# T and T + H in PSUM in place, H0 in four buffers, b2 copied later, and another order of the start

## The diff under test

T is written in place into y in PSUM (`scale`), and the tensor T goes. A new function `add_h` adds H0 to it there, half by half, and `result` adds that to R, which now holds X + beta alone; the addition of H0 to R inside `powers` stays for the last block only. H0 lies in four buffers instead of three. In ScalarE's step, both copies of b2 stand in the second half: that for c = 0 behind the copies of hi, that for c = 1 at the end; they wait for the result that has read y. The slot tables of blocks 3 to 10 are made ahead of those of the other blocks, before VectorE's first step, and the first half of H0 of the second block is made before ScalarE's first step. The waits that `pace` puts before the gathers are others.

```diff
@@ -17,6 +17,7 @@
 HALF = TILES // 2
 BLOCK = P * TILES
 RING = 3
+H_RING = 4
 X_RING = 6
 X_AHEAD = 4
 EPS = 1e-5
@@ -70,6 +71,10 @@
         return self.ring(RING)
 
     @property
+    def hj(self):
+        return self.ring(H_RING)
+
+    @property
     def xj(self):
         return self.ring(X_RING)
 
@@ -105,7 +110,7 @@
     EC = -(-edges // P)
     FULL = edges // EC
     REST = edges - FULL * EC
-    FIRST_BLOCKS = 3
+    FIRST_BLOCKS, SECOND_BLOCKS = 3, 11
     SMALLS = 11
     assert all((place + LAG_DVE_RANK) % BATCH == BATCH - 1 for place in DVE_RANKS)
     assert FULL % 16 and FULL > 16 and REST
@@ -191,7 +196,7 @@
         betas = sb("betas", [P, D], F32)
 
         X = [sb(f"X{j}", [P, TILES, D], F32) for j in range(X_RING)]
-        H0 = [sb(f"H0{j}", [P, TILES, D], F32) for j in range(RING)]
+        H0 = [sb(f"H0{j}", [P, TILES, D], F32) for j in range(H_RING)]
         R = [sb(f"R{j}", [P, TILES, D], F32) for j in range(RING)]
         G = [sb(f"G{j}", [P, TILES, D], F32) for j in range(RING)]
         HOT = [sb(f"HOT{j}", [P, TILES, P], F32) for j in range(RING)]
@@ -199,7 +204,6 @@
         hi = [sb(f"hi{c}", [P, 2, HALF * P], F32R) for c in range(2)]
         lo = [sb(f"lo{c}", [P, 2, HALF * P], F32R) for c in range(2)]
         S = [sb(f"S{c}", [P, 2, HALF * P], F32) for c in range(2)]
-        T = [sb(f"T{c}", [P, HALF, D], F32) for c in range(2)]
         stats = [sb(f"stat{i}", [P, TILES, 6], F32) for i in range(2)]
         msum = sb("msum", [P, TILES], F32)
         mdif = sb("mdif", [P, TILES], F32)
@@ -245,7 +249,8 @@
         hi_done, lo_done = sem("hi_done"), sem("lo_done")
         pre_done, silu_done, y_done = sem("pre_done"), sem("silu_done"), sem("y_done")
         squares_done, biased = sem("squares_done"), sem("biased")
-        xb_done, r_done, t_done, out_done = sem("xb_done"), sem("r_done"), sem("t_done"), sem("out_done")
+        xb_done, r_done, t_done = sem("xb_done"), sem("r_done"), sem("t_done")
+        h_added, out_done = sem("h_added"), sem("out_done")
         pool_passed, way_known, gathered_anew = sem("pool_passed"), sem("way_known"), sem("gathered_anew")
 
         def run_blocks(step):
@@ -380,26 +385,26 @@
             def pace(b, c, k):
 
                 if c == 0 and k == 0:
+                    at_least(pool, xb_done, b.number())
+                elif c == 0 and k == 1:
                     at_least(pool, lo_done, b.half(1, 1, 1))
-                elif c == 0 and k == 1:
-                    at_least(pool, t_done, b.plus(-2).half(0, 1, 1))
-                elif c == 0 and k == 2:
-                    at_least(pool, out_done, b.plus(-2).half(0, 1, 1))
                 elif c == 0:
-                    at_least(pool, lo_done, b.plus(1).half(0, 1, 1))
+                    at_least(pool, t_done, b.plus(-2).half(k - 2, 1, 1))
                 elif k == 0:
+                    at_least(pool, h_added, b.plus(-2).half(1, 1, 1))
+                elif k == 1:
+                    at_least(pool, out_done, b.plus(-2).half(1, 1, 1))
+                elif k == 2:
                     at_least(pool, hot_done, b.number(1, 3))
-                elif k == 1:
-                    at_least(pool, small, b.plus(2).number(SMALLS, 7))
-                elif k == 2:
-                    at_least(pool, xb_done, b.number(1, 1))
                 else:
-                    at_least(pool, r_done, b.number(1, 1))
+                    at_least(pool, small, b.plus(2).number(SMALLS, 6))
 
             def gather(b, c, source, limit, pacer=None, signal=None):
 
                 if b.is_number(FIRST_BLOCKS) and c == 0:
                     pool.wait_ge(slots_ready, 2)
+                if b.is_number(SECOND_BLOCKS) and c == 0:
+                    pool.wait_ge(slots_ready, 3)
                 at_least(pool, agg_done, b.half(0, 1, 2 - 2 * RING))
                 for t in range(c * HALF, (c + 1) * HALF):
                     if pacer is not None:
@@ -486,10 +491,10 @@
             def normalise(b, c):
 
                 act.wait_ge(powers_done, b.number(1, 1))
-                at_least(act, turn_done, b.half(c, 1, 1 - 2 * RING))
-                at_least(act, r_done, b.number(1, 1 - RING))
+                at_least(act, turn_done, b.half(c, 1, 1 - 2 * H_RING))
+                at_least(act, h_added, b.half(1, 1, 1 - 2 * H_RING))
                 for t in range(c * HALF, (c + 1) * HALF):
-                    done = nc.scalar.activation(H0[b.j][:, t, :], X[b.xj][:, t, :], ACT.Relu,
+                    done = nc.scalar.activation(H0[b.hj][:, t, :], X[b.xj][:, t, :], ACT.Relu,
                                                 bias=shift[b.j][:, t:t + 1], scale=rstd[b.j][:, t:t + 1])
                 done.then_inc(h0_done, 1)
 
@@ -511,8 +516,8 @@
                 if b.is_number(0) and c == 0:
                     act.wait_ge(w2c_ready, 1)
                 if b.is_number(1) and c == 0:
-                    act.wait_ge(slots_ready, 2)
-                at_least(act, t_done, b.half(c, 1, -3))
+                    act.wait_ge(slots_ready, 3)
+                at_least(act, out_done, b.half(c, 1, -3))
                 nc.scalar.copy(y[2 * b.ring(2) + c][:].rearrange("p (t d) -> p t d", d=D),
                                b2c[:].unsqueeze(1).to_broadcast([P, HALF, D])).then_inc(biased, 1)
 
@@ -529,6 +534,7 @@
             for c in range(2):
                 normalise(Block(0), c)
             split_high(Block(0), 0)
+            normalise(Block(1), 0)
 
             def step(b):
                 for c in range(2):
@@ -538,13 +544,16 @@
                         silu(b, c)
                     if ahead.exists(NB):
                         split_high(ahead, 1 - c)
+                    if c:
+                        bias(b, 0)
                     if not b.is_number(0):
                         squares(b.plus(-1), c)
-                    if b.plus(1).exists(NB):
+                    if b.plus(1).exists(NB) and not first:
                         normalise(b.plus(1), c)
                     if not first:
                         silu(b, c)
-                    bias(b, c)
+                    if c:
+                        bias(b, 1)
 
             run_blocks(step)
             for c in range(2):
@@ -606,7 +615,7 @@
                 at_least(pe, hi_done, b.half(c))
                 at_least(pe, lo_done, b.half(c))
                 for t in range(HALF):
-                    done = nc.tensor.transpose(za[:, 0, t * P:(t + 1) * P], H0[b.j][:, c * HALF + t, :], ident[:])
+                    done = nc.tensor.transpose(za[:, 0, t * P:(t + 1) * P], H0[b.hj][:, c * HALF + t, :], ident[:])
                 done.then_inc(turn_done, 1)
 
             def sum_edges(b, c):
@@ -738,11 +747,11 @@
                     if b.plus(-2).exists(NB):
                         if place == TILES + 1:
                             x_plus_beta(b.plus(-2))
-                        if place == TILES + 2:
+                        if place == TILES + 2 and b.plus(-2).is_number(NB - 1):
                             residual(b.plus(-2))
                     if b.is_number(NB + 2):
                         if place == 2:
-                            scale(Block(NB - 2), 1)
+                            result(Block(NB - 2), 0)
                         if place == 4:
                             result(Block(NB - 2), 1)
                     dve.wait_ge(small, b.number(SMALLS, count[0]))
@@ -887,6 +896,8 @@
             def one_hots(b):
                 if b.is_number(FIRST_BLOCKS):
                     dve.wait_ge(slots_ready, 2)
+                if b.is_number(SECOND_BLOCKS):
+                    dve.wait_ge(slots_ready, 3)
                 at_least(dve, agg_done, b.half(0, 1, 2 - 2 * RING))
                 nc.vector.tensor_tensor(
                     out=HOT[b.j][:],
@@ -904,7 +915,14 @@
 
                 dve.wait_ge(xb_done, b.number(1, 1))
                 dve.wait_ge(h0_done, b.half(1, 1, 1))
-                nc.vector.tensor_tensor(out=R[b.j][:], in0=H0[b.j][:], in1=R[b.j][:], op=ALU.add).then_inc(r_done, 1)
+                nc.vector.tensor_tensor(out=R[b.j][:], in0=H0[b.hj][:], in1=R[b.j][:], op=ALU.add).then_inc(r_done, 1)
+
+            def add_h(b, c):
+
+                dve.wait_ge(t_done, b.half(c, 1, 1))
+                place = y[2 * b.ring(2) + c][:].rearrange("p (t d) -> p t d", d=D)
+                nc.vector.tensor_tensor(out=place, in0=place, in1=H0[b.hj][:, c * HALF:(c + 1) * HALF, :],
+                                        op=ALU.add).then_inc(h_added, 1)
 
             def scale(b, c):
 
@@ -912,16 +930,21 @@
                 for t in range(HALF):
                     n = TILES + c * HALF + t
                     done = nc.vector.scalar_tensor_tensor(
-                        out=T[c][:, t, :], in0=y[2 * b.ring(2) + c][:, t * D:(t + 1) * D],
+                        out=y[2 * b.ring(2) + c][:, t * D:(t + 1) * D], in0=y[2 * b.ring(2) + c][:, t * D:(t + 1) * D],
```

(22 more changed lines are left out.)

## The computation

```python
# x (50000, 128), src and dst (25000), edge_attr (25000, 128), W1 (256, 256), W2 (256, 128), all float32
h = jnp.maximum(_layernorm(x), 0.0)                # the kernel's H0
agg = segment_sum(edge_attr, src, 50000)           # edge rows summed by node
z = jnp.concatenate([h, agg], axis=-1)
z = silu(z @ W1 + b1)
z = z @ W2 + b2
z = (z - mean(z)) * rsqrt(var(z) + 1e-5) * gamma + beta
return x + (z + h)
```

## Where the time went without the edit

| what | value |
|---|---|
| median of 3 runs | 733.53 us (732.91 to 733.61) |
| profiled execution | time 733.13 us, span 731.6 us, mean granted clock 0.985 |
| busy share of the span | TensorE 96%, VectorE 97%, ScalarE 86%, GpSimd 65% |
| chain that ended last, by engine | TensorE 71%, ScalarE 15%, VectorE 8%, issue 5% |

### Its profile

How to read it: one execution, slowest core, us unless ns; L and a number is a source line. 1 busy time by engine, 2 the same in 40 slices (tenths; PEclk the granted TensorE clock), 3 DMA queues, 4 the chain that set the end, 5 groups by cost and what they waited for, 6 DMA issues and landing times.

```text
span 731.6 us, 15277 instructions
## 1 busy us (share of the span) xinstructions
PE 699.1 (96%) x4520; PEld 586.6 (80%) x4520; DVE 711.7 (97%) x2241; ACT 631.1 (86%) x2037; POOL 472.4 (65%) x412
## 2 busy tenths in 40 slices
PE   6999994889999999999999999999999999999993
PEld 2555552778888989889898988888888888889893
DVE  7999998789999999999999999999999999999997
ACT  7999994688989898989898989898989888898982
POOL 3000005778878877887877787778877877887730
PEclk9999996999999999999999999999999999999997
DMA  6000000023333333334242424242424242432212
GB/s 199 13 1 2 1 1 16 23 65 127 102 117 107 113 111 106 122 101 122 96 135 83 139 79 137 82 139 79 140 79 138 81 138 90 130 98 86 78 43 82
DMA packets 28232, 65.81 MB, mean 90 GB/s; under 512 B 8457, under 2 KB 10012, under 8 KB 28148
## 3 DMA queue, kind: packets, MB, share of 16 engines
q1 hardware_dynamic: 15604, 51.90, 20.2%
q0 software_dynamic: 12544, 12.93, 7.8%
HBM read 51.98 MB, written 25.60 MB: 106 GB/s over the span
## 4 chain that ended last, share of the span: by engine, by line
PE 71%; ACT 15%; DVE 8%; issue 5%; POOL 0%; DVEq 0%; POOLq 0%; ACTq 0%
PE y L647 20%; ACT junk_rank L458 14%; PE pre L631 11%; PE pre L632 11%; PE pre L636 11%; PE za L618 11%; PE za L609 6%; DVE T L914 2%; DVE stat L719 1%; DVE R L924 1%; ACT H L492 1%; DVE guess L766 0%; DVE shift L781 0%; ACT hi L501 0%; DVE lo L900 0%
## 5 line engine op out<-in xcount | busy, mean ns | idle before, releaser
L407 POOL DMA_INDIRECT G<-in_edge_attr_dram,slot_edge x392 | 466.5, 1190 | 229.6 <-DVE slot_edge L870 109.0
L492 ACT ACTIVATE H<-X,shift,rstd 128x128 f32<-128x128 f32 x392 | 162.1, 498 | 60.2 <-DVE shift L781 60.2
L647 PEld LDWEIGHTS y<-w2c,S 128*128 128x128 f32 x1568 | 190.0, 192 | 8.4
L647 PE MATMUL y<-w2c,S 128*128 128x128 f32 x1568 | 190.6, 275 | 0.0
L631 PE MATMUL pre<-hi,w1h 128*128 128x512 f32 x392 | 164.7, 420 | 0.7 <-ACT hi L501 0.7
L632 PE MATMUL pre<-hi,w1l 128*128 128x512 f32 x392 | 155.7, 397 | 0.0
L507 ACT ACTIVATE S<-pre,b1c 128x512 f32<-128x512 f32 x196 | 123.8, 686 | 6.1 <-PE pre L636 6.0
L900 DVE TENSOR_TENSOR lo<-za,hi 128x1024 fp32r<-128x1024 f32 x98 | 119.4, 1218 | 8.2 <-ACT hi L501 8.1
L636 PE MATMUL pre<-lo,w1h 128*128 128x512 f32 x392 | 123.6, 397 | 0.0
L719 DVE BATCH_NORM_STATS2 stat<-X 128x6 f32<-128x128 f32 x392 | 107.8, 282 | 0.0
L618 PE MATMUL za<-HOT,G 128*128 128x128 f32 x784 | 104.6, 277 | 1.9 <-issue 1.9
(11 more groups left out here) (116 smaller groups left out, 968.4 us busy)
## 6 DMA issues: line engine op xcount, KB each, us to landing
X<-in_x_dram SPq DMA_DIRECT2D x48, 512.0 KB, 4.4
out_dram<-R SPq DMA_DIRECT2D x48, 512.0 KB, 2.9
G<-in_edge_attr_dram,slot_edge POOLq DMA_INDIRECT x392, 2.5
X<-in_x_dram SPq DMA_DIRECT2D x1, 424.0 KB
out_dram<-R SPq DMA_DIRECT2D x2, 192.0 KB
w1f<-in_L_gnn_W_dram SPq DMA_DIRECT2D x1, 256.0 KB, 2.8
w2f<-in_L_gnn_W_dram SPq DMA_DIRECT2D x1, 128.0 KB, 2.7
srci<-in_src_dram SPq DMA_DIRECT2D x1, 85.8 KB
```

The costliest lines, as they stand in the source:

```text
L407: nc.gpsimd.indirect_dma_start(G[b.j][:, t, :], None, source, bass.IndirectOffsetOnAxis(ap=slot_edge[:, bass.ds(b.number(TILES, t), 1)], a ...
L492: done = nc.scalar.activation(H0[b.j][:, t, :], X[b.xj][:, t, :], ACT.Relu, bias=shift[b.j][:, t:t + 1], scale=rstd[b.j][:, t:t + 1])
L647: done = nc.tensor.matmul(place[:, t * D:(t + 1) * D], S[c][:, m, t * P:(t + 1) * P], w2c[:, m, :], start=False, stop=True, skip_group_che ...
```

## On the chip

The kernel needs nearly the same time, 0.16% more.

The changed kernel takes 734.63 us (median of 28 runs, 733.84 to 736.35), the kernel before 733.52 us (28 runs, 732.72 to 734.22). The ratio is 1.0016, with a 95% interval of 1.0011 to 1.0022: slower by 0.16%, or about 1.1 us. The profiled execution has a span of 733.4 us, and TensorE's mean granted clock is 0.983.

What follows compares the result with a forecast made beforehand. VectorE was taken to bound the kernel where the change acts. 733.5 us before, + 7.8 us for 46 blocks, - 2.5 us at the start, gave 738.8 us, rounded down to 738 us, range 730 to 743.

Steps and rivals of the forecast that it cites:

- a block gets about 0.17 us longer: VectorE's time per block, summed from its issue times: about 0.17 us more, over 46 blocks +7.8 us.
- The addition of H as two halves in PSUM in place of one in SBUF: In each VectorE block: two additions of 1.22 us together replace one of 1.14 us, +0.08 us.
- The wait between rstd and shift: In each VectorE block: the moved addition had hidden this wait, now exposed, estimated at 0.1 us more.
- The scaling into PSUM: In each VectorE block: scaling writes PSUM instead of SBUF, put at 0 to 0.1 us for eight.
- all filled with its own instructions: VectorE mid-run: the 12.04 us from one shift to the next hold no idle time, only its own instructions.
- The start was put at -2.5 us: Start: tables save about 0.7 us, H's addition leaving the second block's chain 1.1 us; with early H0, -2.5 us taken.
- The end changes little: End of the kernel: little change claimed, with no term for it in the sum.
- The named rival: Shift 1.2 us earlier, ScalarE's 60.2 us wait gone, TensorE freed, cheaper PSUM scaling: about 725 us; faster by over 0.2%: 0.27.

## Afterwards

### Why the prediction was wrong

The forecast was 738 us, 4.5 us more than before, from blocks that get 0.17 us longer and a start that gains 2.5 us. The direction was right, the size was not: the kernel became 1.1 us slower (734.63 against 733.52 us). The errors partly cancel: the blocks cost 7.0 us less than forecast and the start gained 0.8 us more, but the end, put at nothing, cost 3.5 us.

**The main cause.** VectorE's program fills the blocks of both kernels but for some hundredths of a microsecond, so what counts is the sum of the times from one of its starts to the next, and the change leaves that sum nearly as it was: 12.057 us a block against 12.037 us. What it adds, about 0.18 us, is nearly matched: 0.12 us come from two short instructions, shift and m, that a gather no longer lengthens, and 0.02 us from a wait for ScalarE's hi that has gone. The rest is 3.3 us gained at the start, of which 2.3 us are additions only made later, and 3.5 us lost at the end: -3.3 + 0.8 + 3.5 = +1.0 us.

**The step that failed: "a block gets about 0.17 us longer".** It was 0.02 us, because the sum took each short instruction's length as its own and left out what the gathers add to it. The terms themselves add up to 0.18 to 0.28 us, so that 0.17 us was below them already. By start-to-start times from 300 to 542 us they came out so (there the two blocks differ by 0.03 us):

- The addition of H as two halves in PSUM in place of one in SBUF was put at +0.08 us. It measured 1.195 against 1.143 us, +0.05 us.
- The wait between rstd and shift, now with nothing between them, was put at +0.1 us. It measured 0.210 against 0.112 us, +0.10 us, as forecast.
- The scaling into PSUM was put at 0 to +0.1 us. Eight take 2.07 us in both kernels, so it costs nothing.
- Not in the sum at all: shift takes 0.084 us until the next instruction instead of 0.143 us, and m 0.082 instead of 0.146 us, together -0.12 us. The prediction read the 0.22 us of shift as its own cost, but in the kernel before a gather of GpSimd starts beside shift and beside m in nearly every block, and in the changed kernel beside neither.
- Not in the sum either: in the kernel before, the lo behind the result starts 0.03 us after the end of hi in every block from 3 to 47, so it waits for ScalarE. The block was not "all filled with its own instructions". The change moves the copy of b2 behind the copies of hi, which then mostly end 1.2 us ahead of lo, and the two additions ahead of lo take 1.194 instead of 1.214 us, -0.02 us. Some smaller differences add up to +0.03 us.

That the gathers lengthen shift and m was shown by leaving them out: in the kernel before, shift fell from 220 to 160 ns and m from 224 to 167 ns with VectorE's program unchanged. The blocks of the two kernels then differ by 0.075 us (11.89 against 11.82 us), and by about 0.15 us without the wait for hi, which has grown to 0.08 us in the kernel before. So the forecast's 0.17 us is near what VectorE's own instructions cost. The whole kernels differed by 5.1 us then (727.92 against 722.79 us). That this is near the forecast of 4.5 us is chance: the blocks make 3.3 us of it and the end 3.1 us, the start takes 2.0 us away, and the rest lies in a part that varies from execution to execution.

What moved the gathers is read from the traces, and one case bears it out. X + beta holds up a gather, and the next gather starts 1.20 us behind its end in both kernels; the addition of H, 1.14 us, used to bring shift to just this point. And a gather beside the addition of T to R lasts 1.57 us with T in SBUF and 1.00 us with T in PSUM, so that the gather behind it meets m in one kernel and not in the other. In the one pass where an addition of H stands ahead of shift in the changed kernel while gathers run, a gather starts with shift, and shift lasts 0.20 instead of 0.17 us. The new waits ahead of the gathers are not what moved them. Put alone into the kernel before they gave 733.51 against 733.30 us, with shift still at 0.22 us; with the old waits the changed kernel's block stayed at 12.057 us.

The Trainium skill ("SBUF — State Buffer", "Who interferes with whom") says that a VectorE instruction with two inputs in SBUF contends with a GpSimd instruction that reads SBUF, and that the later one is blocked until the first is through. The traces agree for long instructions: a gather that starts 0.06 us after X + beta, whose inputs both lie in SBUF, lasts 2.05 us instead of 1.00 us. They do not agree for short ones. Shift and m have two such inputs as well, and the gather starts 0.02 us after shift, so it would be the one to wait; but it lasts its usual 1.00 us, and it is shift that gets 0.06 us longer.

**The start was put at -2.5 us and measured -3.3 us.** The split tables and the early H0 are worth only 0.5 to 0.7 us of it: with the old start this stretch takes 23.21 us instead of 22.52 to 22.76 us, and the changed kernel took 735.34 us, 0.4 to 0.7 us more. The addition of H leaves two passes there, 2.28 us, not one as forecast. Some 0.45 us of the rest lie between the third block's shift and its first lo (4.56 against 4.11 us), where ScalarE's copy of b2 used to stand ahead of the copies of hi; this was read from the traces and not tried alone.

**"The end changes little" was wrong by 3.5 us.** Additions put off at the start do not vanish when the engine has no idle time: of VectorE's work, 2.5 us more than before stand behind the second subtraction lo of block 46, the last but two. Another 1.1 us is VectorE idle, 0.79 + 0.92 us against 0.19 + 0.44 us, and b2's copy, which now waits for a result, has a share in it: ScalarE stands idle for 2.25 us before it, with the squares behind it. How large that share is was not tried alone. With the last three blocks treated in the old way the kernel took 733.42 us, level with before (ratio 1.0007, 0.9998 to 1.0016). That took away the 0.79 us of idle time and moved the additions, but did not save them.

**The named rival**, an earlier shift that frees TensorE and gives 725 us, did not happen, though its first half did: ScalarE's wait for shift fell from 60.2 to 12.9 us. A wait that disappears on an engine off the bound frees nothing: of VectorE's 12.04 us a block, about 12.02 us were its own instructions.

### What to carry to other kernels

Where the bounding engine has no idle time, add up start-to-start times and ask of every short instruction whether its length is its own. Sort its records by whether an instruction of an engine that it contends with starts beside it; moving one large instruction shifts all these coincidences at once, and so does moving one input of it from SBUF to PSUM. An instruction that starts the same few hundredths of a microsecond behind the end of what it reads, block after block, waits for it, even where the timeline marks no idle time. Work deferred by a pipeline step looks like a gain in the first blocks and comes back at the end, so compare both ends before counting it. A shorter wait on another engine, or a chain that changes its engine, is no evidence of a gain.

### What the runs showed of the hardware

- Two short VectorE instructions of 0.16 to 0.17 us (shift and m, 128x8, both inputs in SBUF) last 0.22 us when a gather starts beside them, and the next one starts 0.06 us later. A conversion of 128x16 to int32 lasts 0.31 us while gathers run and 0.16 us without them.
- A gather is held up by a long VectorE addition with both inputs in SBUF: it lasts 2.05 us when it starts 0.06 us behind the addition's start, and 1.57 us beside the addition of T to R. With T in PSUM it lasts its usual 1.00 us there.
- Scaling 128x128 from PSUM costs VectorE the same into PSUM as into SBUF (eight take 2.07 us in either). Reading it back costs a little more: at the very end four scalings and the wait for the last take 728.06 - 726.83 = 1.23 us through PSUM, against 726.38 - 725.22 = 1.16 us through SBUF.
- All the gathers together cost the kernel before 10.7 us (733.48 - 722.79), though no VectorE instruction waits for them in the profile. Over 44 blocks they cost it 9.6 us (529.57 against 520.00 us) and the changed kernel 7.1 us (530.40 against 523.32 us).
